# A graph attention layer: adj brought in single chunks instead of pairs of chunks

## The diff under test

In all row blocks adj is now asked for chunk by chunk, as the last row block did already, and each chunk has a semaphore for each half. Before, row blocks 0 to 6 asked for two chunks at once (runs of 8 KB of a row), but for the first two chunks of all. The last chunk of the last row block is still cut in two.

```diff
-        adj_loaded = [[sem(f"adj_loaded{m}{half}") for half in range(2)] for m in range(CH // 2)]
-        alone_loaded = [[sem(f"alone_loaded{c}{half}") for half in range(2)] for c in range(CH + 3)]
+        adj_loaded = [[sem(f"adj_loaded{c}{half}") for half in range(2)] for c in range(CH)]
+        end_loaded = [sem(f"end_loaded{half}") for half in range(2)]
...
         def pieces(s):
 
             if s == S - 1:
                 return [(D * c, D) for c in range(CH - 1)] + [(ND - D, D // 2), (ND - D // 2, D // 2)]
-            if s == 0:
-                return [(0, D), (D, D)] + [(2 * D * m, 2 * D) for m in range(1, CH // 2)]
-            return [(2 * D * m, 2 * D) for m in range(CH // 2)]
+            return [(D * c, D) for c in range(CH)]
 
         def landing(s, d0, half):
 
-            if s == S - 1:
-                return alone_loaded[2 + d0 // D + (d0 % D > 0)][half], 16
-            if s == 0 and d0 < 2 * D:
-                return alone_loaded[d0 // D][half], 16
-            m = d0 // (2 * D)
-            return adj_loaded[m][half], (s + (m > 0)) * 16
+            if d0 % D:
+                return end_loaded[half], 16
+            return adj_loaded[d0 // D][half], (s + 1) * 16
```

## The computation

```python
h = x @ W
f1 = h @ a[:64, 0]
f2 = h @ a[64:, 0]
e = leaky_relu(f1[:, None] + f2[None, :], 0.01)
e = where(adj > 0, e, -1e12)
attention = softmax(e, axis=1)
h_prime = attention @ h
y = x + elu(h_prime)
out = (y - mean(y)) / sqrt(var(y) + 1e-5)      # by row
```

## Baseline

| what | value |
|---|---|
| time, median of 3 | 685.99 us |
| the profiled execution | 686.93 us, span 685.1 us, granted clock 0.977 |
| PE busy | 621.2 us (91%) |
| DVE busy | 589.9 us (86%) |
| ACT busy | 569.3 us (83%) |
| POOL busy | 274.5 us (40%) |
| queue of adj (q0) | 40128 packets, 67.11 MB, 98.5% of 16 engines |
| issues of adj | 54 of 1024 KB, 18 of 512 KB, 4 of 256 KB |

### One profiled run, no edit

One profiled execution on the slowest core, in us unless ns is written; L12 is line 12 of the kernel. 1 busy time (PEld: TensorE's weight loads), 2 busy tenths in 40 slices (PEclk: granted clock), 3 DMA queues, 4 the chain that ended last, 5 costly groups with the idle time before them and its releaser, 6 DMA issues.

```text
span 685.1 us, 23351 instructions
## 1 busy us (share of the span) xinstructions
PE 621.2 (91%) x10470; PEld 614.6 (90%) x10470; DVE 589.9 (86%) x963; ACT 569.3 (83%) x597; POOL 274.5 (40%) x326
## 2 busy tenths in 40 slices
PE   4798769999999999999989999899889999999990
PEld 4698769999999999999989999799889999999990
DVE  3689999789988999999968898688877899798987
ACT  2697758899969996999949999599967999699950
POOL 4199972252334209932316113432126233431032
PEclk9999989999999999999999999999999999999995
DMA  8999999999999999999999999999999999999910
GB/s 167 107 109 109 108 108 97 107 109 108 109 119 109 108 110 118 108 109 110 109 119 108 108 109 117 110 110 109 108 119 108 110 109 107 119 107 107 90 25 18
DMA packets 44775, 72.87 MB, mean 106 GB/s; under 512 B 1664, under 2 KB 17024, under 8 KB 44672
## 3 DMA queue, kind: packets, MB, share of 16 engines
q0 software_dynamic: 40128, 67.11, 98.5%
q1 hardware_dynamic: 2336, 2.36, 1.1%
q10 hardware_dynamic: 2208, 1.87, 1.0%
HBM read 270.57 MB, written 2.10 MB: 398 GB/s over the span
## 4 chain that ended last, share of the span: by engine, by line
PE 62%; DMA 14%; DVE 10%; POOL 6%; issue 5%; ACT 2%; another core or an unknown queue 1%; ACTq 0%; DVEq 0%; POOLq 0%
PE acc L914 48%; DMA marks<-in_adj_dram 13%; PE turned L898 12%; DVE edges L658 3%; DVE edges L652 2%; DVE seen L684 2%; POOL tree L430 1%; POOL tree L432 1%; ACT signs L518 1%; PE acc L851 1%; DMA w_in<-in_L_gnn_W_dram 1%; POOL marks L378 1%; ACT raw L484 1%; POOL tree L410 0%
## 5 line engine op out<-in xcount | busy, mean ns | idle before, releaser
L518 ACT ACTIVATE signs<-f1row,f2huge 128x1024 fp8e4<-128x1024 f32 x512 | 539.3, 1146 | 21.1 <-DVE edges L652 19.3
L914 PE MATMUL acc<-parts,edges 128*128 128x130 f16 x8192 | 512.0, 221 | 6.2 <-DVE edges L652 3.2
L914 PEld LDWEIGHTS acc<-parts,edges 128*128 128x128 fp8e5 x8192 | 479.6, 98 | 7.7 <-DVE f1row L593 4.3
L652 DVE TENSOR_TENSOR edges<-turned,signs 128x512 int32<-128x512 int32 x256 | 175.7, 686 | 59.6 <-PE turned L898 51.8
L684 DVE TENSOR_TENSOR seen<-seen,marks 128x512 int32<-128x512 int32 x256 | 219.1, 856 | 0.3
L898 PE MATMUL turned<-ident,marks 128*128 128x128 bf16 x2048 | 157.4, 220 | 29.6 <-DVE edges L658 15.4
L658 DVE TENSOR_TENSOR edges<-turned,edges 128x512 int32<-128x512 int32 x256 | 174.6, 682 | 0.3
L378 POOL DMA_DIRECT2D marks<-in_adj_dram x76 | 58.4, 771 | 259.3 <-DVE seen L684 223.2
L898 PEld LDWEIGHTS turned<-ident,marks 128*128 128x128 bf16 x2048 | 125.6, 98 | 34.1 <-DVE edges L658 23.0
L484 ACT COPY raw<-acc 128x390 f32<-128x390 f32 (+1 forms) x48 | 18.3, 459 | 60.1 <-PE acc L914 59.2
L259 POOL TENSOR_TENSOR sums<-h,q 128x520 f32<-128x520 f32 (+1 forms) x15 | 17.8, 1189 | 16.2 <-DVE parts L264 16.2
(11 more groups left out here) (111 smaller groups left out, 212.8 us busy)
## 6 DMA issues: line engine op xcount, KB each, us to landing
marks<-in_adj_dram POOLq DMA_DIRECT2D x54, 1024.0 KB, 50.7
marks<-in_adj_dram POOLq DMA_DIRECT2D x18, 512.0 KB, 55.4
x_all<-in_x_dram SPq DMA_DIRECT2D x1, 2048.0 KB, 8.9
out_dram<-dev ACTq DMA_DIRECT2D x7, 256.0 KB, 10.6
marks<-in_adj_dram POOLq DMA_DIRECT2D x4, 256.0 KB, 58.4
out_dram<-dev SPq DMA_DIRECT2D x1, 256.0 KB, 2.6
w_in<-in_L_gnn_W_dram ACTq DMA_DIRECT2D x2, 16.0 KB, 5.4
a_in<-in_L_gnn_a_dram ACTq DMA_DIRECT2D x1, 0.5 KB, 6.8
```

What stands on the lines that cost most here:

```text
L518: nc.scalar.activation(signs8[:, d % 4, :, c], f1row[:, side], ACT.Relu, bias=f2huge[:, 2 * d + c:2 * d + c + 1], scale=HUGE, saturate=Fal ...
L652: nc.vector.tensor_tensor(pos32[:, d % 4], turned32[:, d % 2], signs32[:, d % 4], ALU.bitwise_and) \
L914: last = nc.tensor.matmul(at(kind, k), made[:, d % 4, P * k:P * k + P, c], parts[:, t, kind], start=(d == 0 and c == 0 and k == k0), stop= ...
```

## Measured

The kernel now needs 0.7% more time.

The kernel with single chunks takes 691.25 us (median of 5, 690.19 to 692.57) against 686.83 us for the kernel before in the same five rounds: a ratio of 1.007, 95% interval 1.005 to 1.0089. It is 4.4 us slower. The span of the profiled execution is 688.4 us, 3.3 us more; it is the fastest of the five, so the traces show a little less than the medians do.

What follows compares the result with a forecast made beforehand. The prediction took the stream of adj and TensorE as almost level bounds. Earlier chunk use was paid back by a slower stream, 0 to +3 us, with work ending at 668 to 670 us; forecast 687 us, range 679 to 695.

Steps and rivals of the forecast that it cites:

- The stream is nearly even with TensorE: Whole kernel: the queue of adj is never empty, at 108 to 110 GB/s mostly, and TensorE runs almost level with it.
- The 54 further issues: On GpSimd: 54 more issues of 0.74 us each, claimed to be off the path because GpSimd mostly waits.
- Shorter runs are slower: Transfers of adj formerly in pairs: 4 KB runs lengthen 495 us of stream by about 1.8%, 9 us.
- The waits for a pair: TensorE at pair starts, 320 to 520 us: 11.0 us in six waits can shrink or go; first chunk usable 9.6 us early.
- The last row block: End of kernel: first chunk arrives near 591 us, then 4.5 us and 73 us of TensorE; work ends at 668 to 670 us.
- the sum: End of TensorE's work: one chunk's earlier use (-9.6 us) against some 8 us later arrival, netting 0 to +3 us.
- The other side: Whole kernel: 4 KB runs move as fast as 8 KB ones, the waits go, about 677 us; faster given 0.22.

## Looking back

### Why the prediction was right on the direction, and what it sized wrongly

**The cause.** The kernel is held by the stream of adj, and runs of 4 KB (single chunks) make that stream slower than runs of 8 KB (pairs of chunks). The change gave 691.25 us against 686.83. With the computation left out, a kernel that brings in adj and stores zeros takes 638.1 us in runs of 8 KB and 647.2 us in runs of 4 KB. With runs of 4 KB put into the kernel before and every wait left by pairs, it took 692.8 us against 686.9; with as many issues as after the change but runs of 8 KB, it took 687.6 us. In the whole kernel the end is set by chunk 6 (of 0 to 7), the last but one of the last row block: before, it landed at 643.8 us and TensorE turned it from 646.2 us on; after, it lands at 649.2 us, TensorE waits for it, and the same work of some 20 us stands behind it. That is the 3 us by which TensorE ends later.

**The stream is nearly even with TensorE: right in kind.** The prediction held that the queue of adj is never empty and that TensorE runs almost level with it. The DMA share stays full until about 650 us after the change, and an issue waits 57 us to land. TensorE is the faster of the two, though: before the change its last row block took 75.2 us from the first turn (590.6 us) to the end (665.9 us), while the queue brings a chunk in about 10 us and a row block in 80. The prediction had 9.6 us for a chunk, by a rate of 109 GB/s that holds other transfers too; the packets of adj alone made 105 GB/s from 20 to 600 us. The 54 further issues of 0.74 us on GpSimd were said to be off the path; 130 issues with the long runs made no difference that can be measured (ratio 1.001, interval 0.9997 to 1.0024).

**Shorter runs are slower: right, a little too large, and read from unlike stretches.** The prediction set 110 and 111 GB/s (pairs) against 106 and 107 (single chunks) and made 1.8% of it, 9 us for the part in pairs. But the windows with 110 and 111 GB/s were not quiet: each holds part of a store of output rows, and after the change, with runs of 4 KB, the same two windows show 110 again. That the reading came near is partly luck. In windows without a store the rate of all transfers goes from 108 GB/s before to 107 after:

```profile
130.00:180.00 50.00, 49.49 (x876) 49.32 (x874) 45.74 (x73) 50.00 (x49) 17.27 (x17) 1.00 1.06 108
```

```profile
130.00:180.00 50.00, 50.00 (x888) 50.00 (x886) 47.41 (x74) 50.00 (x50) 22.30 (x23) 1.00 1.12 107
```

With the computation left out, the two lengths differ by 1.4%, 9.1 us over all of adj. The pairs were 54 issues of 1024 KB, 56.6 of 67.1 MB (the prediction wrote 54 MB), so their part is about 7.7 us. The Trainium skill, on the page "DMA: Bandwidth & Descriptors", section "Why small descriptors are slow (HBM only)", has a fixed cost of about three cycles per packet beside beats of 32 bytes; by it a run of 4 KB would cost 131 cycles and two of them 262, against 259 for one of 8 KB, an estimate of 1.2% more on the side that reads. The 1.4% measured agrees in direction and nearly in size, though no run here shows that this is where the time goes.

**Not all of it reached the end of the stream.** The last packet of adj is through at 653.9 us before and at 659.1 us after: 5.2 us later, less than 7.7. After the change the stretch from 646 to 670 us moves 49 GB/s over 24 us, before 29 GB/s. The kernel before had a thin stretch near 100 us that the changed one has not. The windows of these two stretches in the kernel before (busy time of each engine, granted clock, DMA share and GB/s):

```profile
86.00:122.00 36.00, 30.22 (x504) 30.05 (x502) 33.28 (x45) 23.68 (x23) 17.87 (x16) 0.91 1.02 103
646.00:670.00 24.00, 21.04 (x373) 20.87 (x370) 21.78 (x45) 14.71 (x19) 6.53 (x15) 1.00 0.24 29
```

The same windows after the change:

```profile
86.00:122.00 36.00, 27.83 (x451) 27.56 (x450) 33.02 (x41) 22.00 (x21) 21.82 (x21) 0.86 1.12 107
646.00:670.00 24.00, 23.24 (x412) 23.09 (x410) 21.66 (x40) 13.87 (x15) 6.63 (x15) 1.00 0.47 49
```

That gives back 4 GB/s over 36 us, 0.14 MB or 1.3 us. The 1.2 us left are not accounted for by these rows.

**The waits for a pair: a gain that came, and was lost again.** The prediction took up to 9.6 us for being able to use the first chunk of a pair before the second is in, and set 8 us of late arrival against it. Where the pair waits were, from 300 to 530 us, they did shrink, from 11.0 us in six to 5.7 us in five. TensorE began row block 6 (of 0 to 7) at 507.5 us, against 513.0 before and 517.6 with runs of 4 KB and waits by pairs, so waiting by chunk was worth 10 us there. But a consumer that no longer waits for a pair runs up against the slower stream: 12.3 of the 16.4 us of waiting now come after 500 us, 2.3 of 13.0 us did before. Chunk 6 of the last row block lands at 649.2 us with either kind of wait, and TensorE began on it at once after the change, and at 651.5 us with the waits by pairs. So 2 us of the 10 are left at the end; between the medians it is 1.6 us, with intervals that overlap.

**The last row block: the step that failed.** The prediction looked only at the arrival of its first chunk, near 591 us, and took the rest as 4.5 + 73 us of TensorE that nothing holds up. The first chunk held TensorE until 588.8 us. But TensorE then waited again at nearly every chunk, five times and 5.1 us, the last time until 649.2 us. A chunk arrives about every 10 us in this block (588.8 us to 649.2 us for six of them) and TensorE needs 9.04 us for one (four times 0.45 + 1.81 us), so whatever slack there is shrinks by 1 us a chunk. Before, the first chunk lay ready 8.0 us early (landed at 582.6 us, turned from 590.6 us on) and chunk 6 still 2.4 us early, and TensorE waited for none. With the stream 5.4 us later there, the slack was gone. So the prediction counted as pure TensorE a block that was paced by the stream for 60 of its 80 us.

That TensorE's work ended at 669.1 us, inside the 668 to 670 us that were forecast, is luck. TensorE began the block 2.2 us sooner than forecast, the block without waits is 75.2 us and not 77.5, and the waits and their after-effects, put at nothing, made it 5.0 us longer. The three nearly cancel. The end before, which the prediction put at 667 us, was at 665.9 us, so the same end is 3.3 us later and not 1 to 3.

**The total.** 687 us was forecast as the likeliest, 0 to 3 us more than before, with 0.43 on no change beyond 0.5% and 0.35 on slower. The time was 691.25 us, 4.4 us or 0.7% more, inside the range of 679 to 695 but in the less likely class. In the traces the difference is 3.3 us, just above the 0 to 3 of the sum, because the end before was put 1.1 us too late while the errors in the end after cancelled. The other 1.1 us up to the difference of the medians is more than this pair of traces shows. The other side, as fast a stream at 4 KB and some 677 us, is excluded by the two kernels without computation, 638.1 and 647.2 us.

### What to carry to other kernels

When a queue is full for the whole span and its consumer is a little faster (here 75 us of TensorE for a row block against 80 us of stream), price a change of shape in the stream first: 1.4% of a 640 us stream was more than all that finer waits could give back. Then follow the arrival of every piece up to the last, and not of the first alone: the piece with the least slack sets the end. Finer waits pay only where the stream has slack; where it has none, the consumer meets each piece sooner and waits for it anyway. The price of a run length can be read from a stretch of the same kernel that already uses it, if both stretches hold the same other transfers, and a bare kernel with only the transfers measures it in one run without the computation's noise.

### What was not expected of the hardware

Bringing adj in with nothing beside it is hardly faster than doing so under full load. With the computation left out and runs of 8 KB, the slices are flat at 107 to 108 GB/s written, against 108 to 110 in most of the whole kernel, whose slices hold its other transfers (5.8 MB) too; the packets of adj by themselves made 107.3 GB/s from 20 to 600 us without the computation and 105.0 with it. Written bytes are a quarter of those read here, so 107 GB/s are 428 GB/s read. The Trainium skill, on the page "DMA: Bandwidth & Descriptors", section "Where 436 GB/s comes from", has a ceiling of 435.2 GB/s that it places at the SBUF ports; the 428 GB/s agree with the number, while the bytes written into SBUF are only 107 GB/s of it.

A packet's own time hardly shows in the stream. From the shares of the queue without the computation, the mean packet with runs of 8 KB (2 KB written) took 16 x 636.3 us x 1.046 / 33792 = 0.315 us and with runs of 4 KB (1 KB written) 16 x 645.1 us x 1.103 / 67584 = 0.168 us: two short ones together took 0.022 us, or 7%, more than one long one, where the stream lost 1.4%. Most of the 7% is covered by the overlap of packets: the DMA share in the middle of the stream rises from 1.06 to 1.12. Whether the shorter read or the shorter write of a packet costs the 1.4% wasn't tried.
